# Power-series tokens, attention and experts in one kernel: half of a complex doubling by ScalarE, another order of the turns, list tables in float32r, and a last store by two queues

**Profiler page.** The page is one execution under the profiler, slowest core; times in us unless marked ns, Lnnn a source line. Parts: engine busy times, 40 slices in busy tenths (PEclk is TensorE's granted clock), DMA queues, the critical chain, the costliest instruction groups (busy, mean ns, idle before and its releaser), DMA issues. The chain is left out here.

```text
span 910.9 us, 19612 instructions
## 1 busy us (share of the span) xinstructions
PE 816.4 (90%) x7270; PEld 702.5 (77%) x7270; DVE 627.4 (69%) x1345; ACT 459.4 (50%) x973; POOL 509.9 (56%) x650
## 2 busy tenths in 40 slices
PE   3246589999999999999999799899999999999998
PEld 3246477667777677777666679899999999999887
DVE  6999646688888989887572686756456456465276
ACT  4121121577776676666464232456666566565332
POOL 0999232335454455765445782557777777773700
PEclk9566689799999999999696699999999999999999
DMA  9222269395876566656302221346667667662482
GB/s 311 89 61 59 59 148 122 60 143 85 145 100 100 84 100 90 91 84 91 49 15 60 60 62 30 107 96 142 159 125 153 151 127 156 146 125 36 53 282 93
DMA packets 107525, 96.71 MB, mean 106 GB/s; under 512 B 30024, under 2 KB 104616, under 8 KB 107432
## 3 DMA queue, kind: packets, MB, share of 16 engines
q1 hardware_dynamic: 91640, 73.92, 39.3%
q0 software_dynamic: 15360, 21.15, 13.9%
q10 hardware_dynamic: 432, 0.39, 0.3%
HBM read 40.99 MB, written 28.65 MB: 76 GB/s over the span
## 5 line engine op out<-in xcount | busy, mean ns | idle before, releaser
L1734 PE MATMUL bank<-xt,split 128*128 128x320 f32 (+4 forms) x1440 | 236.7, 321 | 2.8 <-DVE xt L1877 1.5
L1734 PEld LDWEIGHTS bank<-xt,split 128*128 128x128 f32 (+1 forms) x1440 | 215.0, 179 | 14.7 <-issue 3.7
L926 DVE TENSOR_REDUCE mx<-bank 128x2 f32<-128x512 f32 x256 | 164.8, 686 | 45.5 <-PE bank L1110 44.8
L856 ACT ACTIVATE pr<-bank 128x512 f32<-128x512 f32 x256 | 139.6, 598 | 45.0 <-PE bank L1114 43.8
L1963 DVE TENSOR_TENSOR hf<-bank,sg 128x320 f32<-128x320 f32 (+5 forms) x123 | 63.6, 517 | 140.7 <-ACT sg L1855 138.8
L2019 POOL DMA_INDIRECT sum_scratch<-yb,sum_row x75 | 120.1, 1601 | 48.8 <-ACT yb L1834 30.8
L1765 PE MATMUL bank<-split,hid 128*128 128x256 f32 (+1 forms) x1008 | 123.1, 280 | 0.0
L1855 ACT ACTIVATE sg<-bank 128x320 f32<-128x320 f32 (+5 forms) x123 | 56.7, 461 | 128.3 <-PE bank L1734 121.6
L1765 PEld LDWEIGHTS bank<-split,hid 128*128 128x128 f32 (+1 forms) x1008 | 119.9, 188 | 0.5
L2010 POOL DMA_INDIRECT xg<-y_scratch,sum_row x80 | 85.5, 1069 | 55.4 <-issue 19.8
L1110 PE MATMUL bank<-split 48*128 48x256 f32 x512 | 103.2, 318 | 9.4 <-DVE mx L926 5.4
(11 more groups left out here) (223 smaller groups left out, 1366.4 us busy)
## 6 DMA issues: line engine op xcount, KB each, us to landing
split<-raw SPq DMA_DIRECT2D x189, 128.0 KB, 4.9
raw<-in_L_ffn_w_gate_dram SPq DMA_DIRECT2D x16, 352.0 KB, 3.9
raw<-in_L_ffn_w_up_dram SPq DMA_DIRECT2D x16, 352.0 KB, 4.5
sum_scratch<-zero SPq DMA_DIRECT2D x1, 4736.0 KB, 17.8
h_scratch<-h_out SPq DMA_DIRECT2D x32, 128.0 KB, 2.7
y_scratch<-y SPq DMA_DIRECT2D x16, 256.0 KB, 2.9
raw<-in_L_ffn_w_down_dram SPq DMA_DIRECT2D x16, 256.0 KB, 4.7
out_dram<-h_tok SPq DMA_DIRECT2D x7, 512.0 KB, 3.4
```

Source lines behind the costliest of these rows:

```text
L856: A_(pr[:, 2 * (i % 4) + k].rearrange("p t s -> p (t s)"), psum[S2B + k], ACT.Exp, scale=SCALE).then_inc(p_ready, 1)
L926: nc.vector.tensor_reduce(mx[:, :, 2 * j + k], psum[S1B + k].rearrange("p (t s) -> p t s", t=QT), AX.X, ALU.max).then_inc(s1_max, 1)
L1734: last = mm(psum[bank + q % 2][0:FW[f], 0:cw], gu[:, l, dt, g, f * P:f * P + FW[f]], x_view(i, r)[:, dt, c0:c0 + cw], start=(m == 0), stop ...
```

**Starting point.**

| what | before |
|---|---|
| time, median of three runs | 907.71 us |
| the profiled execution: its time, its span | 912.69 us, 910.9 us |
| busy share of the span: PE, DVE, ACT, POOL | 90%, 69%, 50%, 56% |
| 40 to 114 us: busy PE, DVE, ACT, POOL | 40.66, 62.83, 12.01, 53.61 us |
| mean granted clock of TensorE: 40 to 114, 200 to 430, 430 to 455, 455 to 478, 478 to 500 us | 0.64, 1.00, 0.66, 1.00, 0.61 |
| one operation of VectorE in a token group, 128x256, 128x512, 128x1024 | 0.42, 0.69, 1.23 us |
| one of the six operations of GpSimd in a token group, 128x512 | 1.26 us |
| chain that ended last: experts' products L1734 and L1765 | 25% and 13% of the span |

**Reference program.**

```python
def tok(log_dt, inv_A_real, A_imag, B_ri, C_ri, L):        # C_ri is x: 16 x 256 x 64 complex
    dtA = (-jnp.exp(inv_A_real) + 1j * A_imag) * jnp.exp(log_dt)[:, None]
    dA = (1.0 + dtA / 2) / (1.0 - dtA / 2)
    V = jnp.exp(jnp.log(dA)[:, :, None] * jnp.arange(L))   # the powers dA**l, l < 256
    return 2.0 * jnp.einsum('chn,hnl->chl', C * B[None], V).real
h = tok(...)                                               # 16 x 256 x 256
h = h + attention(layernorm(h))                            # 16 heads of 16
n = layernorm(h)
vals, idx = top_k(softmax(n @ router_w + router_b), 2)     # 16 experts, 640 places each
h = h + n + mlp(n, shared) + sum of the two experts' outputs times vals
```

**Patch.**

1. TensorE turns b, then z in four steps among the eight steps of x, and no longer x, b and then z; the first doubling waits only for the first z. In the second and third doubling z and the scratch of one product lie in PSUM.
2. In the last doubling of a group VectorE makes the products with the real part of z as before, and those with the imaginary part for 3 of 16 rows; ScalarE makes the other 13 as one activation of 128x64 with a scale for each partition. The product with the 192nd power comes between; then VectorE makes an addition and a subtraction of 128x512 each.
3. A group's store is issued in halves as they are copied out; the last half of the last group is issued by ScalarE's queue.
4. The one-hot tables are float32r and not float32, lie in free parts of the weights' split buffer, have more buffers, and hold plain token numbers, so that one shift at the end goes. ScalarE's first split of expert weights now waits for all lists.

```diff
@@ make_tokens @@
+        g3_ps = bank_all.rearrange("p (b n) -> p b n", b=8)[:, 4:8:3, 512 - C * GP:512]
+        z1_ps = psum[6][:, 0:3 * J].rearrange("p (i j) -> p i j", i=3)
+        z2_re, z2_im = psum[4][:, 192:192 + J], psum[7][:, 192:192 + 2 * J].rearrange("p (i j) -> p i j", i=2)
+        ORDER = ["B", "z0", "x0", "x1", "z1", "x2", "x3", "x4", "z2", "x5", "x6", "x7", "z3"]
+        def store(eng, g, s):
+            for j in range(2):
+                eng.dma_start(h_v[g, j, s], h_out[64 * j:64 * j + 64, g % 2, s]).then_inc(stored[g % 2], 16)
@@ sync @@
-                sp.wait_ge(out_ready, 2 * g + 2)
-                for j in range(2):
-                    for s in range(2):
-                        sp.dma_start(h_v[g, j, s], h_out[64 * j:64 * j + 64, g % 2, s]).then_inc(stored[g % 2], 16)
+                for s in range(2):
+                    if (g, s) != (NG - 1, 1):
+                        sp.wait_ge(out_ready, 2 * g + s + 1)
+                        store(sp, g, s)
@@ scalar @@
+            act.wait_ge(tr_copied, ALL_COPIED)
+            A_(z1_ps, z_all[:, 1], ACT.Copy).then_inc(z_low_ready, 1)
+            A_(z2_re, z_all[:, 2, 0], ACT.Copy).then_inc(z_low_ready, 1)
+            A_(z2_im, z_all[:, 2, 1:3], ACT.Copy).then_inc(z_low_ready, 1)
...
+            def by_imaginary(g):
+                act.wait_ge(half_ready, g + 1)
+                for j in range(JA):
+                    last = A_(w_v[:, :, j], w_pow[:, g % 2, :, j, 0:LB // 2], ACT.Copy,
+                              scale=z_all[:, K64 - 1, 1, g * GP + j:g * GP + j + 1])
+                last.then_inc(turned_ready, 1)
...
             for g in range(NG):
+                if g + 1 < NG:
+                    by_imaginary(g + 1)
                 copy_out(g)
                 if g + 2 < NG:
-                    set_up(g + 2)
+                    set_z(g + 2)
+                    set_w(g + 2)
@@ vector @@
-                dve.wait_ge(tr_copied, CP_B + (3 if k < 2 else 6))
+                if k == 0:
+                    dve.wait_ge(tr_copied, COPIES[AT["z0"]])
+                    zr, zi, t = z_all[:, 0, 0], z_all[:, 0, 2:0:-1], w_t[:, :, :, 0:m]
+                else:
+                    dve.wait_ge(z_low_ready, 2 * k - 1)
+                    if k == 2:
+                        dve.wait_ge(zc_ready, 2)
+                    zr, zi = (z1_ps[:, 0], z1_ps[:, 2:0:-1]) if k == 1 else (z2_re, z2_im[:, ::-1])
+                    t = t_ps[:, 0:n].rearrange("p (r j l) -> p r j l", r=2, j=J)
...
-                for k, m in STEPS:
+                for k, m in STEPS[:2]:
...
+                dve.nop().then_inc(half_ready, 1)
+                k, m = STEPS[2]
+                ch.tick(TT(by_real, w[:, :, :, 0:m], z_ps[b][:, k - KW, 0].unsqueeze(1).unsqueeze(3).to_broadcast(shape),
+                           ALU.mult))
+                ch.tick(TT(w_v[:, :, JA:], w[:, :, JA:, 0:m], z_ps[b][:, k - KW, 1, JA:].unsqueeze(1).unsqueeze(3)
+                           .to_broadcast([P, 2, GP - JA, m]), ALU.mult))
                 dve.wait_ge(g128_ready, g + 1)
...
+                dve.wait_ge(turned_ready, g + 1)
+                ch.tick(TT(w[:, 0, :, m:2 * m], by_real[:, 0], w_v[:, 1], ALU.add))
+                link(TT(w[:, 1, :, m:2 * m], by_real[:, 1], w_v[:, 0], ALU.subtract))
                 dve.nop().then_inc(w_ready, 1)
@@ attend, experts: the tables of the lists @@
+        last_cs = sb("last_cs", [P, router.NSLOT], F32R)
+        spare = [wide_r[:, room * b + 2 * NP * S:room * (b + 1)] for b in range(NB)]
+        router.rows_of = [[(spare[n // 2][:, n % 2 * P:(n % 2 + 1) * P],
+                            spare[2][:, router.NSLOT * n:router.NSLOT * (n + 1)] if n < 3 else last_cs[:])
+                           for n in range(4)]]
...
-    BUFFER = {8: 0, 9: 1, 10: 0, 11: 1, 12: 2, 13: 0, 14: 1, 15: 2}
+    BUFFER = {8: 0, 9: 1, 10: 2, 11: 3, 12: 4, 13: 5, 14: 6, 15: 0}
...
+        free = [weights.region_flat(2)[:, 2 * DT * 4 * P:], weights.region_flat(1)]
...
+                if n == 0:
+                    act.wait_ge(router.list_ps, T // router.QT)
...
-        V.tensor_scalar(sum_row, sum_row, 1, None, ALU.logical_shift_right).then_inc(done, 1)
```

More of the change, by code:

```diff
@@ L59, in make_tokens @@
     KP = 8
+    JA = 13
     W0 = 8
@@ L93, in make_tokens @@
         w_u = sb("w_u", [P, 2, J, W0 // 2])
+        w_v = sb("w_v", [P, 2, GP, LB // 2])
         h_out = sb("h_out", [P, 2, 2, 512])
@@ L110, in make_tokens @@
         start_ready = sem("start_ready")
+        z_low_ready, half_ready, turned_ready = sem("z_low_ready"), sem("half_ready"), sem("turned_ready")
+        g192_ready = sem("g192_ready")
         zc_ready = sem("zc_ready")
@@ L120, in make_tokens @@
         h_v = h_dram.rearrange("(g q j s) c (a b) -> g j s (c a) q b", j=2, s=2, a=A, q=QG)
-        CP_B = NCB + 2
-        Z_COPIED = CP_B + 3 * (KP // 2)
+        ORDER = ["B", "z0", "x0", "x1", "z1", "x2", "x3", "x4", "z2", "x5", "x6", "x7", "z3"]
+        AT = {name: n for n, name in enumerate(ORDER)}
+        COPIES = list(itertools.accumulate({"B": 2, "z": 3, "x": 1}[name[0]] for name in ORDER))
+        ALL_COPIED = COPIES[-1]
+        def store(eng, g, s):
+            for j in range(2):
+                eng.dma_start(h_v[g, j, s], h_out[64 * j:64 * j + 64, g % 2, s]).then_inc(stored[g % 2], 16)
         block = ctx.enter_context(nc.Block())
@@ L156, in _, with b_copy, x_copy, z_copy @@
             A_(a_exp[:], a_raw[:], ACT.Exp).then_inc(exp_ready, 1)
-            for n in range(NCB):
-                act.wait_ge(tr_ready, n + 1)
-                A_(g_all[:, :, 2 * n:2 * n + 2, 0].rearrange("p r c j -> p c r j"),
[L160 to L168, removed]
+            def b_copy():
+                act.wait_ge(tr_ready, AT["B"] + 1)
+                for r in range(2):
+                    A_(w_low[:, r, :, 0], psum[AT["B"] % 4][:, r * J:(r + 1) * J], ACT.Copy,
+                       scale=-2.0 if r else 2.0).then_inc(tr_copied, 1)
+            def x_copy(n):
+                at = AT[f"x{n}"]
+                act.wait_ge(tr_ready, at + 1)
+                A_(g_all[:, :, 2 * n:2 * n + 2, 0].rearrange("p r c j -> p c r j"),
+                   psum[at % 4].rearrange("p (c r j) -> p c r j", c=2, r=2), ACT.Copy).then_inc(tr_copied, 1)
+            def z_copy(q):
+                at = AT[f"z{q}"]
+                act.wait_ge(tr_ready, at + 1)
+                v = psum[at % 4].rearrange("p (k r j) -> p k r j", k=2, r=2)
                 k2 = slice(2 * q, 2 * q + 2)
@@ L172, in _, with set_z, set_w @@
                 A_(z_all[:, k2, 2], v[:, :, 1], ACT.Copy, scale=-1.0).then_inc(tr_copied, 1)
-            act.wait_ge(tr_copied, Z_COPIED)
-            def set_up(g):
-                js = bass.ts(g, GP)
+            b_copy()
+            z_copy(0)
+            x_copy(0)
+            x_copy(1)
+            z_copy(1)
+            for n in range(2, 5):
+                x_copy(n)
+            z_copy(2)
+            for n in range(5, NCB):
+                x_copy(n)
+            z_copy(3)
+            act.wait_ge(tr_copied, ALL_COPIED)
+            A_(z1_ps, z_all[:, 1], ACT.Copy).then_inc(z_low_ready, 1)
+            A_(z2_re, z_all[:, 2, 0], ACT.Copy).then_inc(z_low_ready, 1)
+            A_(z2_im, z_all[:, 2, 1:3], ACT.Copy).then_inc(z_low_ready, 1)
+            def set_z(g):
                 if g >= 2:
                     act.wait_ge(w_ready, g - 1)
-                A_(z_ps[g % 2][:], z_all[:, KW:KW + 4, :, js], ACT.Copy).then_inc(zc_ready, 1)
+                    act.wait_ge(g192_ready, g)
+                A_(z_ps[g % 2][:], z_all[:, KW:KW + 4, :, bass.ts(g, GP)], ACT.Copy).then_inc(zc_ready, 1)
+            def set_w(g):
+                js = bass.ts(g, GP)
                 if g == 0:
@@ L192, in copy_out @@
                     A_(h_out[:, g % 2, s], psum[2 * (g % 2) + s], ACT.Copy).then_inc(out_ready, 1)
-            set_up(0)
-            set_up(1)
+                if g == NG - 1:
+                    act.wait_ge(out_ready, 2 * NG)
+                    store(act, g, 1)
+            def by_imaginary(g):
[4 more added lines that the diff above has]
+                last.then_inc(turned_ready, 1)
+            set_z(0)
+            set_z(1)
+            set_w(0)
+            set_w(1)
+            by_imaginary(0)
             weights.split_high(act)
             for g in range(NG):
+                if g + 1 < NG:
+                    by_imaginary(g + 1)
                 copy_out(g)
                 if g + 2 < NG:
-                    set_up(g + 2)
+                    set_z(g + 2)
+                    set_w(g + 2)
         @block.vector
@@ L246, in _ @@
                 m = 1 << k
-                dve.wait_ge(tr_copied, CP_B + (3 if k < 2 else 6))
+                n = 2 * J * m
                 shape = [P, 2, J, m]
-                link(times(w_low[:, :, :, m:2 * m], w_low[:, :, :, 0:m],
-                           z_all[:, k, 0].unsqueeze(1).unsqueeze(3).to_broadcast(shape),
```

(91 more changed lines are left out.)

9 lines of the change are left out of this document (3 added, 6 removed).

**Effect.** New time over old: 0.989, so faster.

| | before | after |
|---|---|---|
| time, median (lowest to highest) | 907.78 us (903.15 to 908.58, 4 runs) | 896.54 us (894.63 to 897.56, 4 runs) |
| ratio to before, 95% interval | | 0.989 (0.9859 to 0.9921) |
| profiled execution: time, span | 912.69, 910.9 us | 897.56, 895.8 us |
| first product of the attention | 116.2 us | 105.8 us |
| first product of the experts | 520.1 us | 504.7 us |

The kernel became 11.2 us faster by the medians, 1.1% by the ratio. Measured again on another chip, side by side with the kernel before, it took 894.04 us against 906.63 (ratio 0.9862, 0.9815 to 0.991). The profiled execution of before was one of its longer ones, so its 15.1 us longer span is more than the change is worth.

The account below looks back on a forecast made before the run. VectorE was taken to bound the token stage, its savings going straight to the stage's end. The terms, 4 + 5.6 + 1 + 3.5 = 14.1 us, took 907.7 to about 893.6 us, with a range of 885 to 902.

Parts of the forecast that it names:

- The direction: Whole kernel: a chance of 0.90 for faster by over 0.5%, 0.08 for within 0.5%, 0.02 for slower.
- the mechanism of the token stage: Token stage: VectorE is the bound, and what it saves goes straight to the stage's end, since attention awaits the last store.
- Start of the groups: Token stage, doublings before the groups: groups begin near 27.3 us and not at 31.44, 4 us saved.
- The groups: Token stage, last doubling on VectorE: 0.7 us less in each of eight groups, 5.6 us in all.
- The last store: End of the token stage: issuing the last store by two queues gives about 1 us.
- The lists: 16 listings on TensorE: float32r takes 0.2 to 0.4 us off each, 3 to 6 us, of which 3.5 counted.
- The rival: Attention: shifted, it draws two more slow clock stretches, ScalarE's activations not hidden, ending about 913 us; chance of slower 0.02.

**Why the prediction was right, with its terms one by one.**

The main cause of the measured 11.2 us is the token stage, which VectorE sets and which the attention waits for. It became 10.4 us shorter: the attention's first product moved from 116.2 to 105.8 us. With the token stage changed alone the kernel took 893.8 us against 907.1 on one chip, and 896.2 against 906.6 on another, so 10.4 to 13.3 us of the time are the tokens'. The list tables changed alone gave 2.4 us, and on top of the new tokens 2.2.

The forecast was 893.6 us, 14.1 us less, in a range of 885 to 902; the kernel took 896.5. The direction and the mechanism of the token stage held; two terms were too large, the last store's and the lists'. The terms as measured, 4.4, 5.6, 0.45 and 2.2 to 2.4 us, add up to about 12.7. The second chip's 12.6 us agree; the first chip's 11.2 stand for 7.2 to 12.8 by the interval of their ratio.

**Start of the groups: forecast 4 us, measured 4.4.** The groups were said to begin near 27.3 us and began at 27.08. The forecast did not say which part gives how much. With x turned first as before and all else changed, they begin at 28.25 us: the order of the turns is worth 1.2 us. Of the other 3.2 us, 0.5 lie before the first doubling, where TensorE had turned x sooner, which is not explained; 2.7 lie between the first doubling and the groups, where z and a scratch now stand in PSUM. The second doubling still waits, 1.94 us in the changed kernel, for ScalarE's copy of z, which comes behind all the copies of turned data. The PSUM part is VectorE and GpSimd out of each other's way: while both read two operands from SBUF, VectorE's operation on 128x1024 took 2.16 us and GpSimd's on 128x512 1.69 to 2.25; with one operand of VectorE in PSUM they take 1.23 and 1.26. That it is GpSimd, and not the place by itself, the kernel before shows: VectorE's operation on 128x512 with both operands in SBUF took 0.69 us before GpSimd started, as long as with one in PSUM, and 1.62 us beside it.

```profile
21.76 0.69 DVE L241 TENSOR_TENSOR w_t<-w_low,z_all 128x512 f32<-128x512 f32 x1
...
22.44 1.72 POOL L304 TENSOR_TENSOR g_t<-g_all,z_all 128x512 f32<-128x512 f32 x1 [16.35 <-ACT z_all L172]
23.09 1.62 DVE L243 TENSOR_TENSOR w_low<-w_t,w_u 128x512 f32<-128x512 f32 x1
```

The Trainium skill, page "SBUF — State Buffer", section "Who interferes with whom", says that a VectorE instruction with two SBUF inputs contends with a GpSimd instruction that reads SBUF, and that one with at most one such input, outside the modes that take both ports, does not. The trace agrees, with 1.62 against 0.69 us and 2.16 against 1.23.

**The groups: forecast 0.7 us each, 5.6 in all, measured 0.7.** A group on VectorE went from 9.20 to 8.46 us, and from the first group's start to the last one's end the eight took 73.1 us before and 67.5 after, 5.6 less. As forecast, two operations of 1.23 us became one of 0.35 and two of 0.69. ScalarE's 13 activations took 3.25 us, a little under the 3.4 of the forecast, and ended 0.35 us before VectorE wanted them. GpSimd's period stayed at 8.1 us, just below. With the last doubling given back to VectorE the kernel took 901.5 us, 4.9 to 7.4 above the whole change's medians elsewhere, and the attention started 8.0 us later; 9.47 us a group there is 0.3 more than before, because ScalarE's copy of z was then released later. So the length of VectorE's group sets the stage.

**The last store: forecast 1 us, measured 0.45.** From the end of the last copy out of PSUM to the attention's first product it was 116.18 - 110.87 = 5.31 us, and is 105.80 - 100.94 = 4.86. The two queues did shorten the issuing: it ended 2.66 us behind the last copy (at 113.53 us) and ends 1.39 behind it (at 102.33). But the last transfers took 2.7 us from issue to landing before and take 3.3 to 3.6, so that 0.8 of the 1.3 us went again. This term was mis-sized: a forecast of 1 us leaves no room for slower transfers. No run changed the store alone.

**The lists: forecast 3.5 us, measured 2.2 to 2.4.** The forecast took a listing for 8 float32 products that hold TensorE for 1.0 us, and let it fall by 0.2 to 0.4 us in float32r, for which it had no row. Both were wrong. A listing holds 4 products: a float32 product is recorded as two instructions and a float32r one as one. At full clock, from its start to the next product, it fell from 0.80 or 0.85 us to 0.36 in the experts and from 0.95 to 0.47 in the attention, which is 7.0 to 7.8 us over 16; at half clock it fell from 1.79 to 0.88. Only about a third of this reached the time, and the step that failed is that nothing else would change with the products.

One part went into a wait. In the first units of the shared expert, where 8 listings stand between products, the stretch fell from 53.8 or 54.1 us to 51.2 to 51.6, some 2.5 us out of 3.5 to 3.9. With the shorter listings TensorE is earlier at the first product on the turned tokens and waits 1.99 us there for VectorE's part of them, where with the tokens changed alone it had been idle for 0.85 us:

```profile
513.56 4.58 PE L1828 MATMUL bank<-xt,split 128*128 128x512 f32 x12 [1.99 <-DVE xt L1977]
```

Another part goes with the clock, and this the forecast had in no term. TensorE's mean granted clock over an execution had a median of 0.945 with the tokens changed alone (0.940 to 0.947, 6 runs) and of 0.938 with the lists changed too (0.933 to 0.949, 6 runs) on one chip, ranges that overlap; on another it was 0.939 in the kernel before (23 runs) and 0.9345 with the lists changed alone (12 runs). As an estimate, 0.0045 to 0.007 of some 900 us is 4 to 6 us of TensorE at full clock. The experts point the same way: with the old lists they took 337.0 to 338.4 us in three profiled executions, with the new ones 338.3 to 340.1 in six, three of which ran their first 10 us at a mean granted clock of 0.83.

TensorE's time in the listings does cost: with every list product made twice the kernel took 899.6 us in place of 894.0, 5.5 us for 7.2 us more of products. But in that kernel a listing holds TensorE for 0.81 and 0.92 us, no longer than in float32, and still it lies 3.4 us above the kernel with the old lists on the same chip (896.2 us), with a median clock of 0.938. The ranges of the two overlap (898.0 to 901.1 and 895.0 to 900.2 us), so this speaks for, and does not prove, a cost of the new lists beside the products' length. Which of their type, places, buffers and waits would bring it, and why the clock is lower, the runs do not show.

**The rival: a shifted attention that draws more of the clock's slow stretches, 913 us.** It did not come: up to 200 us the attention ran at a mean granted clock of 0.91 in the changed kernel and at 0.90 in the kernel before. The slow stretches of the kernel before (430 to 455 us and 478 to 500 us) moved but did not multiply: the page's slices show 0.8, 0.8, 0.7, 0.6 from 425 to 515 us, where the kernel before had 0.6, 0.9, 0.6, 0.6 from 433 to 524 us. Executions of one and the same kernel differ by the clock: the kernel before ranged from 902.7 us at a mean granted clock of 0.945 to 914.0 us at 0.927 in 23 runs. A range of some us for it was right.

**What to carry to other kernels.**

When one engine's period sets a stage, moving part of one operation to an idle engine gains what the period loses, if the other engine's part fits under work that the first one has anyway; put that work between, as the product with the 192nd power stands here, and look which engine is next (here GpSimd, 0.35 us below). Look at operand places before moving work: z and a scratch tile in PSUM took an operation of 2.16 us down to 1.23 beside a busy GpSimd, at the price of three short copies by ScalarE (0.26 to 0.49 us). And a cheaper operation on an engine that is 90% busy need not be worth its full price: 7 us of shorter list products were worth 2.2 to 2.4. Price it stage by stage, look what the engine waits for when it gets there earlier, and compare the granted clock over all runs of both kernels.

**What the runs showed of the hardware that was not expected.**

A float32 product is recorded as two instructions and takes more than twice the time of a float32r one at 80 columns: 0.80 to 0.85 us for four against 0.36, though both are recorded as f32.

The granted clock's slow stretches differ between executions of the same program. The whole change had, from the attention's start to 200 us, a mean granted clock of 0.91 in one profile and of 0.97 in another, and took 293.8 and 291.6 us from the attention's first product to the last turn of its normalized tokens. The first stretch of the first of the two (columns: stretch, its length, busy PE, PEld, DVE, ACT, POOL, granted clock, DMA share, GB/s):

```profile
105.80:200.00 94.20, 90.05 (x675) 68.48 (x676) 63.09 (x129) 40.77 (x84) 32.83 (x75) 0.91 0.77 114
```

The change of the lists, which only makes TensorE's products shorter and moves tables, came with a lower mean granted clock over the whole execution, 0.938 against 0.945 in the median of six runs each, with ranges that overlap.

In the kernel before TensorE ran at half clock, 1.2 GHz of 2.4, almost all of these two stretches, although it was over 90% busy in them:

```profile
437.00:454.00 17.00, 16.04 (x105) 10.19 (x105) 9.59 (x26) 6.44 (x12) 9.72 (x17) 0.50 0.42 65
481.00:499.00 18.00, 17.36 (x107) 10.90 (x100) 3.73 (x7) 7.94 (x14) 11.15 (x22) 0.53 0.25 76
```

Just before the first, from 436 to 437 us, it had waited 0.63 us for VectorE's maximum. But with the tokens changed alone such waits of 0.64 to 0.74 us at 423, 428 and 432 us were followed by no fall, and the clock fell only at 461 us. So such a wait alone does not tell when the clock falls, and the runs do not settle what does.
